# Shared-expert stages: activation in place in PSUM, cast and subtraction bank by bank from there

**Profile.** One profiled execution on the slowest core, in us unless ns is written; L12 is line 12 of the kernel. 1 busy time (PEld: TensorE's weight loads), 2 busy tenths in 40 slices (PEclk: granted clock), 3 DMA queues, 4 the chain that ended last, 5 costly groups with the idle time before them and its releaser, 6 DMA issues. The chain is left out here.

```text
span 1124.2 us, 23411 instructions
## 1 busy us (share of the span) xinstructions
PE 765.2 (68%) x8246; PEld 565.5 (50%) x8247; DVE 685.1 (61%) x1553; ACT 488.6 (43%) x1001; POOL 506.0 (45%) x578
## 2 busy tenths in 40 slices
PE   0579404940689885048999878996973687888870
PEld 0354102630578775035677545663642466777760
DVE  7967856940356654666777645683760674665654
ACT  4543133410455553353566434553642334555543
POOL 2126735876155666350113163235227080666560
PEclk9969856975798998569999988996997788999985
DMA  8011003141122221500001010101101031222218
GB/s 240 25 51 43 0 17 77 45 78 49 53 62 66 68 70 37 133 5 21 18 21 27 19 46 25 26 22 47 22 16 43 15 69 41 66 69 70 65 31 225
DMA packets 97518, 59.71 MB, mean 53 GB/s; under 512 B 29287, under 2 KB 90608, under 8 KB 97426
## 3 DMA queue, kind: packets, MB, share of 16 engines
q1 hardware_dynamic: 86722, 39.84, 14.8%
q0 software_dynamic: 9088, 16.88, 4.9%
q10 hardware_dynamic: 1616, 1.77, 0.6%
HBM read 27.80 MB, written 23.81 MB: 46 GB/s over the span
## 5 line engine op out<-in xcount | busy, mean ns | idle before, releaser
L1778 DVE TENSOR_REDUCE ARENA<-banks 128x2 f32<-128x512 f32 (+1 forms) x192 | 126.9, 688 | 101.5 <-PE banks L1560 56.5
L798 POOL DMA_INDIRECT slots<-ARENA,PLACE x128 | 150.3, 1174 | 73.3 <-DVE PLACE L782 35.4
L1304 ACT ACTIVATE ARENA<-banks,ARENA 128x256 f32<-128x256 f32 x312 | 122.2, 477 | 63.8 <-PE banks L1250 40.5
L1221 POOL DMA_INDIRECT expert_out_g<-ARENA x78 | 90.1, 1156 | 79.1 <-DVE ARENA L1325 59.4
L1221 POOL DMA_INDIRECT expert_out_f<-ARENA x78 | 91.2, 1169 | 75.7 <-DVE ARENA L1325 55.6
L1264 PE MATMUL banks<-W2H,ARENA 128*128 x624 | 119.7, 224 | 4.2 <-issue 4.0
L1265 PE MATMUL banks<-W2H,ARENA 128*128 x624 | 119.8, 224 | 3.8 <-issue 3.8
L1263 PE MATMUL banks<-W2L,ARENA 128*128 x624 | 119.3, 224 | 4.0 <-issue 4.0
L1340 DVE CAST ARENA<-ARENA 128x1024 f16<-128x1024 f32 x78 | 55.5, 711 | 103.9 <-ACT ARENA L1304 90.5
L1725 ACT ACTIVATE ARENA<-banks 128x1536 f32<-128x1536 f32 x64 | 92.0, 1437 | 56.8 <-PE banks L1591 53.0
L830 POOL TENSOR_TENSOR NRM<-RSTATS 128x2 f32<-128x2 f32 x15 | 3.0, 199 | 231.0 <-DVE RSTATS L1800 230.9
(11 more groups left out here) (300 smaller groups left out, 2217.5 us busy)
## 6 DMA issues: line engine op xcount, KB each, us to landing
ARENA<-slots SPq DMA_DIRECT2D x78, 129.0 KB
XT<-in_w SPq DMA_DIRECT2D x18, 256.0 KB, 4.8
ARENA<-expert_out_f SPq DMA_DIRECT2D x8, 512.0 KB, 7.2
ARENA<-ARENA SPq DMA_DIRECT2D x128, 32.0 KB
ARENA<-expert_out_g SPq DMA_DIRECT2D x8, 512.0 KB, 7.2
slots<-EMPTY SPq DMA_DIRECT2D x16, 129.0 KB
slots<-ARENA,PLACE POOLq DMA_INDIRECT x128
ARENA<-ARENA SPq DMA_DIRECT2D x128, 2.0 KB
```

The source lines that it names most:

```text
L798: nc.gpsimd.indirect_dma_start(xs, bass.IndirectOffsetOnAxis(ap=t.PLACE[:, k, i:i + 1], axis=0), ROWI[:, i, :], None).then_inc(sent[h], 16)
L1221: nc.gpsimd.indirect_dma_start(yo, bass.IndirectOffsetOnAxis(ap=target, axis=0), Y[i % 4][:, h], None, bounds_check=2 * NT * P - 1, oob_is ...
L1304: ins = nc.scalar.activation(HF[i % 2][:, m], UP[i % 2][:, m], ACT.Gelu, bias=BIAS[i % 4][:, m:m + 1], scale=1.0 / WS)
L1778: dve.tensor_reduce(out, src, AX.X, ALU.max).then_inc(m_red, 1)
```

**Timings so far.**

- median of 3 runs: 1131.44 us (1130.84 to 1133.46)
- the profiled execution: its own time, its span: 1125.96 us, 1124.2 us
- busy: PE, DVE, ACT, POOL: 68%, 61%, 43%, 45%
- stage "f": first `up`, last `merge_step`, last scatter issued: 181.97, 244.24, 277.47 us
- stage "g": first Gelu, last scatter issued, last `merge_step`: 880.98, 926.64, 936.50 us
- starts of the last four casts (L1063) in "g": 913.29, 918.79, 924.28, 929.77 us
- `merge_step` (L1070) x16: 685 ns each

**Reference program.**

```python
x = x + _L0_ffn_ref(_layernorm(x), ...)        # twice: stages "f" and "g"

logits = xf @ gate_w + gate_b                  # two of eight experts for each row
top_w, top_i = jax.lax.top_k(logits, K)
...
shared = gelu(xf @ ws1 + bs1, approximate=False) @ ws2 + bs2     # 128 -> 512 -> 128
return (out + shared).reshape(orig_shape)
```

**Change tried.** Gelu now writes its result back to the PSUM bank that it read, and HF is no longer used. VectorE handles the four banks of a group one after the other: it casts a bank to float16 in SBUF and subtracts that from the bank. `up` of the next group waits for the subtraction of a bank (`split`) where it waited for the Gelu (`hidden`); `split` is counted by bank.

```diff
             def up(g):
                 for m in range(MT):
 
-                    pe.wait_ge(hidden, MT * g + m + 1)
+                    if g >= 1:
+                        pe.wait_ge(split, MT * (g - 1) + m + 1)
                     ms, xs = slice(P * m, P * m + P), slice(BANK * g, BANK * (g + 1))
...
             def down(g):
-                pe.wait_ge(split, g + 3)
+                pe.wait_ge(split, MT * (g + 1))
                 pe.wait_ge(merged, g + 1)
...
             act.wait_ge(primed, 1)
-            act.sem_inc(hidden, MT)
             for g in range(NG):
-                act.wait_ge(split, g + 1)
                 for i in range(MT):
                     act.wait_ge(up_mm, MT * g + i + 1)
-                    nc.scalar.activation(HF[:, g % 2, i, :], t.psum[i], ACT.Gelu,
+                    nc.scalar.activation(t.psum[i], t.psum[i], ACT.Gelu,
                                          bias=BIAS[:, i:i + 1], scale=1.0 / WS).then_inc(hidden, 1)
...
-            dve.sem_inc(split, 2)
             dve.sem_inc(down_mm, 2)
...
             def split_step(g):
                 dve.wait_ge(down_mm, g + 1)
-                dve.wait_ge(hidden, MT * g + 2 * MT)
-                dve.tensor_copy(H16[:, g % 2, 0], HF[:, g % 2]).then_inc(high, 1)
-                dve.wait_ge(high, g + 1)
-                dve.tensor_tensor(H16[:, g % 2, 1], HF[:, g % 2], H16[:, g % 2, 0], ALU.subtract).then_inc(split, 1)
+                for i in range(MT):
+                    dve.wait_ge(hidden, MT * g + i + 1)
+                    dve.tensor_copy(H16[:, g % 2, 0, i], t.psum[i]).then_inc(high, 1)
+                    dve.wait_ge(high, MT * g + i + 1)
+                    dve.tensor_tensor(H16[:, g % 2, 1, i], t.psum[i], H16[:, g % 2, 0, i], ALU.subtract).then_inc(split, 1)
```

**Outcome.** New time over old: 1.020, so slower.

The kernel became slower: 1150.21 us (median of 10 runs, 1142.71 to 1156.81) against 1127.63 us (median of 10, 1121.76 to 1133.46), a ratio of 1.020, 95% interval 1.0164 to 1.0236. Every ratio here compares runs in the program's fast state alone, against the kernel before measured beside them, while a median is of all runs. The profiled execution of the new kernel has a span of 1151.3 us, that of before 1124.2 us.

The account below looks back on a forecast made before the run. The prediction took GpSimd's scatter issue to bound stage "f" and the TensorE and VectorE chain to end "g", whose loop VectorE would then bound. 1131.4 - 13.5 + 6 gave about 1124 us, between 1118 and 1130.

Parts of the forecast that it names:

- a gain of 13.5 us in the first shared stage "f": Stage "f": 58 GpSimd issues fall from mean 1.241 to 0.96 us, 16 us, less 2 to 3 us waiting for places.
- a loss of 6 us in the second, "g": Stage "g": eight groups, bound by VectorE, lose 5 to 6 us, adjusted for an earlier first cast and TensorE's clock.
- VectorE no longer holds up GpSimd: Shared stages: VectorE operations with an operand in PSUM do not hold up GpSimd's issue; 2.73 us under a subtraction, 0.96 alone.
- as estimated from other PSUM reads: VectorE per bank: a 512-wide copy from PSUM takes about 0.68 us, the subtraction 0.683 us.
- VectorE's loss is hidden behind GpSimd: Stage "f": VectorE's slower work costs nothing, as its last merge starts at 244.24 us and GpSimd issues scatters until 277.47.
- took back 2 to 3 us: Stage "f": deduction from the 16 us for GpSimd's wait for places, which a slower VectorE delivers later.
- not 6.2: Loop in "g": VectorE needs 4 x 1.37 + 0.69 = 6.2 us a group and becomes the bound; it was 5.5, TensorE full.
- The strongest way to the other side: Rival: casts from PSUM still hold up GpSimd, "f" gains nothing, "g" loses 6 us: 1137.5 us; slower had chance 0.06.
- VectorE's slack: Stage "f": VectorE's last merge starts at 244.24 us, while the next stage waits for GpSimd's scatters, issued until 277.47.

**Why the prediction was wrong.**

It forecast 1124 us, a gain of 13.5 us in the first shared stage "f" and a loss of 6 us in the second, "g"; the kernel takes 1150.21 us against 1127.63. The main cause: GpSimd's indirect DMAs ("scatters"), freed from VectorE, follow each other unbroken and stop TensorE for 52.2 us of stage "f".

**Right: VectorE no longer holds up GpSimd.** With one operand in PSUM, cast and subtraction take 0.684 and 0.692 us a bank, as estimated from other PSUM reads, and an indirect DMA of GpSimd takes 0.973 us on average instead of 1.22, against 0.96 alone. The Trainium skill, "SBUF — State Buffer", section "Who interferes with whom", says that a VectorE instruction with at most one SBUF input, outside its two-port modes, does not contend with GpSimd. This trace agrees (0.973 us). The same section says that a cast of SBUF tiles in a two-port mode and GpSimd shut each other out for a whole instruction, and that a subtraction of two SBUF inputs contends with GpSimd's reads, though a probe saw `tensor_tensor` not stall DMAs. Here the subtraction did stall them, up to 2.73 us, and the measurement decides. In the trace of before, a scatter that began under a whole-group cast or subtraction (1.23 or 2.29 us) ended 0.82 to 0.85 us after it. When the same work was issued from SBUF in pieces of 0.43 and 0.69 us, a scatter that began under a piece mostly ended some 0.83 us after that piece, though the next pieces ran on, so it lost little: in "f" 18 scatters of 64 met a whole-group operation and took 1.85 us on average, 24 met a piece and took 1.09, and those that met none took 0.98 in both kernels.

**The step that failed: "VectorE's loss is hidden behind GpSimd", with TensorE's pace in "f" taken as given.** The prediction let GpSimd alone end "f" and gave scatters no effect on TensorE. This is the main cause of the outcome. Scatters that follow each other every 1.26 us stop TensorE, by a way that is open: in "f" it stood for 52.2 us in gaps in which it waited for no other engine (2.8 us before). The last merge of "f", VectorE's addition to the residual, moved from 244.24 to 295.04 us, past the last scatter, and the next stage began 15.7 us later instead of 13.5 us earlier. Scatters were delayed as well, since the places (addresses) of the next 1,024 rows come out of the same chain: GpSimd waited 6.5, 13.7 and 7.3 us for them, where the prediction took back 2 to 3 us. Three runs carry this. With the scatters put behind the last matmul of "f", gaps fell to 0 and the stretch from first Gelu to last merge from 112.8 to 65.2 us. With a pause after each scatter, 1.57 us from start to start, gaps fell to 3.8 us and the whole change cost nothing measurable (ratio 1.0013, 0.9985 to 1.004). And in the kernel before, cutting VectorE's cast and subtraction into four pieces each, with no other change, lowered the scatters' mean from 1.22 to 1.02 us and brought 40.1 us of gaps and a ratio of 1.0126 (1.0071 to 1.018). So VectorE's long operations had, by holding up GpSimd, kept TensorE fed.

**Mis-sized: the loss in "g", 9.0 us for 6.** The loop turned in 5.89 us a group, not 6.2, because each subtraction overlaps the next operation by some 0.08 us. But the gaps struck here too: "g" took 64.5 us with unbroken scatters, 55.5 before, and 59.9 and 60.8 with a short and a long pause after each scatter, which left no gaps; so VectorE's share alone was 4.4 to 5.3 us. With Gelu writing to SBUF and all else as in the change it took 56.1 us: the shorter casts there (0.43 us) leave VectorE time, and gaps of 2.0 us were made up for. So the two shares do not simply add: the short pause gives back 4.6 us of the 9.0, leaving PSUM gives back 8.4.

**The strongest way to the other side was the wrong one.** It let VectorE keep holding up GpSimd; the slowdown came from GpSimd being free. The sign was to be had from the trace of before: in its attention stage 16 unhindered scatters run from 658.90 to 679 us, and TensorE starts 4 matmuls between 675 and 680 us against 59 between 655 and 660. In "f" itself the merge at 244.24 us, from which the prediction measured VectorE's slack, came 6.7 us after the last matmul that it needed had started (237.53), under unbroken scatters.

**Open: how scatters stop TensorE.** In the gaps it starts a handful of instructions, then none for 0.5 to 2.1 us, most often 0.7 or 1.4; the DMA engines are busy for a share of 0.16. Its finished work is announced late too: after the change, one merge of "f" started at 220.88 us, though its last matmul had started at 209.45; the semaphore update came at 220.85. With the scatters put behind the last matmul, all eight such updates of "f" came after 0.23 us. The Trainium skill, "DMA: Bandwidth & Descriptors", section "Queues, rings and completion order", has the refill of instructions run on the same DMA engines as a kernel's queues, which makes late refills a candidate. The trace speaks against it: from 209 to 231 us it has no packet of an instruction queue, while 13.1 us of gaps lie there, and a late refill would not hold back the update of a matmul that has run. The instruction queue's packets of 16 KB took 0.92 to 1.46 us in "f" after and 1.06 to 1.50 before, so they are not slower. What it is instead was not tried, and no run separates GpSimd's issuing from the transfers that it issues. Every execution on record carries a span and a granted clock, so each was recorded in some way, and none shows whether the recording itself has a part in the gaps.

**What to carry to other kernels.**

Before taking away a wait that holds up an engine off the critical path, look elsewhere in the trace for what the others do while that engine runs unhindered; here the attention stage had the answer. Read TensorE's "issue" idle time against GpSimd's bursts of indirect DMAs, and the start of whatever waits for TensorE against its last matmul. Where gaps without a partner end with the burst, try pacing the DMAs rather than speeding them up: here 0.3 us more for each took the changed kernel from 22.6 us above the kernel before, measured beside it, to 0.6 us. And 33 us of slack ahead of another engine is no safety when a change can slow an engine through something other than its waits.

**What the runs showed of the hardware that was not expected.**

Indirect DMAs of GpSimd, 128 rows each, 16 or more in a row: at 1.26 us from start to start TensorE had gaps of 52.2 us in one stage, at 1.36 us 42.1, at 1.57 us 3.8, at 2.0 us none. Between 1.36 and 1.57 us the effect all but ends. The gaps begin some 6 us into a burst at the earliest and end within 3 us of its last DMA. While such a burst ran, the semaphore update of a finished matmul came up to 11.4 us after the matmul's start; with no scatters in the stage it came after 0.23 us. The granted TensorE clock falls to 0.50 in them (215 to 225 us), 1.2 GHz, the lower of its two levels, after TensorE had been busy for 0.95 of 5 us.
